# An audio tower with a mixture of experts on one Trainium2 core: range flag and branch in front of the last norm product, last feature sums as router products in PSUM, router weights spread by row-tile products

### Which function is being tuned?

```
a = x W1 + b1;  up = down = 0
8 times:  up = relu(a + shift_right(up) W2 + b2);  down = relu(a + shift_left(down) W2 + b2)
h = relu(x W3 + b3 + shift_right(up) W4 + b4 + shift_left(down) W4 + b4)
xn = layernorm(h);  q, k, v, and the gates i, f, o from xn
per token: M = f M + i v k^T;  n = f n + i k;  y = sigmoid(o) * (M q) / max(|n q|, 1e-6)
h = h + rmsnorm(y) * norm_scale
xb = layernorm(h)
feat = mean of xb over the 64 sequences            # 256 tokens x 64 channels
w = softmax(feat Wr + br)                          # one weight for each token and each of 8 experts
per expert e: z = relu(bn2(relu(bn1(xb W1_e + b1_e)) W2_e + b2_e)) Wo_e + bo_e
out = h + sum over e of w_e * z_e
```

### What does the change do?

1. The range work moves. VectorE's maxima (range_parted) come in turn 8, after the norm products of that turn; TensorE's transpose comes at the start of turn 9, ahead of step 5; VectorE's reduction and flag (range_check) follow its rms add in turn 9.
2. In turn 9, y is multiplied on VectorE and no longer on POOL.
3. Step 6 moves on TensorE from behind the centring products to behind the rms products, and on ScalarE to behind the exponentials of the rms norm.
4. On VectorE the last group's two norm products move behind the branch (b["xn2_last"]). On TensorE the branch still stands behind step 7, which follows the variance products.
5. POOL no longer sums the last group into feat. TensorE adds XN2 of that group straight to the logits in PSUM: eight products, four pieces of the group by two halves of the tokens.
6. The softmax takes both halves of the tokens in each instruction. Its last multiply writes wn four times over, 32 columns apart; two transposes put that into QB[3], one copy makes wt with the eight experts' rows at partitions 0, 32, 64 and 96.
7. The spread is made by eight products of 8 rows of wt with a pattern of ones and zeros (pick, built on VectorE in turn 9), one row group for each expert pair, once for either order of the halves. VectorE copies one order to WM[0] and ScalarE the other to WM[1], both from PSUM.
8. TensorE's order is l1(7), l3(0), bias_out, l3(1) and on, and VectorE's copy BOW stands between weigh(2) and weigh(3).

What is left of the diff after this cut are declarations, semaphore names, the waits of the plain form, and the lines that only disappear.

```diff
@@ tiles @@
         WM = [AT[:, 0:4, 0:T], AT[:, 4:8, 0:T]]
+        WM_BY_PAIR = AT[:, :, 0:T].rearrange("p (v j) c -> p j v c", v=2)
-        wb = NN[:, :].rearrange("p (t c) -> p t c", t=2)
+        wn = M[:, 0:2 * P].rearrange("p (t j r) -> p t j r", t=2, r=32)
-        wt = Q[0:E, 0:T]
+        wt = Q[:, 0:T]
...
@@ gpsimd: turn @@
+                last_late = it == G + 1 and not plain
-                if late:
+                if late and not last_late:
                     for h in range(2):
                         pool.wait_ge(s["rr_out"], 2 * l + h + 1)
...
-                if late:
+                if late and gl < G - 1:
                     for n in range(SB):
...
-            turn(G + 1, False, True)
...
             plain_pass(pool, plain_turn, clear_feat)
+            nc.gpsimd.memset(M[:, 0:2 * P], 0.0).then_inc(b["wn_cleared"], 1)
@@ scalar: turn, after the exponentials of rr_out (from behind sq2_out) @@
+                if last_late:
+                    act.wait_ge(s["oe_out"], 2 * G)
+                    ahead_step(6)
@@ scalar: behind plain_pass @@
+            act.wait_ge(b["nmx"], 1)
+            nc.scalar.activation(wx, wx, ACT.Exp).then_inc(b["ex"], 1)
+            act.wait_ge(b["w_mm"], 1)
+            nc.scalar.activation(WM_BY_PAIR[:, 2:4], QBALL[:, 1024:2048].rearrange("p (j v c) -> p j v c", j=2, v=2),
+                                 ACT.Identity).then_inc(b["ws_out"], 1)
@@ tensor: turn @@
                 if last_late:
+                    pe.wait_ge(range_max, 1)
+                    pe.wait_ge(s["den_sq"], 2 * G - 1)
+                    pe.transpose(QB[0][0:1, 0:P], wide_f[:, 0:1], ident[:, :]).then_inc(range_mm, 1)
                     ahead_step(5)
...
                         same_half(QB[2 + h], mean_mat, SQL[:, hs(h)], s["rms_mm"])
+                if last_late:
+                    ahead_step(6)
...
                         center(QB[2 + h], h, hh(gl, h), s["l2c_mm"])
-                if last_late:
-                    ahead_step(6)
@@ tensor: behind turn(G + 1) @@
-            pe.wait_ge(range_max, 1)
-            pe.transpose(QB[0][0:1, 0:P], wide_f[:, 0:1], ident[:, :]).then_inc(range_mm, 1)
             ahead_step(7)
...
             plain_pass(pe, turn, wait_cleared, ahead_step)
-            pe.wait_ge(s["feat_out"], SB * G)
+            pe.wait_ge(s["feat_out"], SB * (G - 1))
+            pe.wait_ge(wide_ready, 1)
+            pe.wait_ge(s["den_sq"], 2 * G)
             for t in range(2):
-                pe.matmul(QB[t][:, 0:E], feat[:, P * t:P * t + P], wr[:, :], start=True, stop=False)
-                pe.matmul(QB[t][:, 0:E], ones_row[:, :], br_row[:, :], start=False, stop=True)\
-                    .then_inc(b["lg_mm"], 1)
+                pe.matmul(QB[t][:, 0:E], ones_row[:, :], br_row[:, :], start=True, stop=False)
+                pe.matmul(QB[t][:, 0:E], feat[:, P * t:P * t + P], wr[:, :], start=False, stop=False)
+            for n in range(SB):
+                pe.wait_ge(b["xn2_last"], n // 2 + 1)
+                for t in range(2):
+                    o = (G - 1) * PC + T * n + P * t
+                    mm = pe.matmul(QB[t][:, 0:E], XN2[:, o:o + P], wr[:, :], start=False, stop=(n == SB - 1))
...
+            pe.wait_ge(b["wn"], 1)
             for t in range(2):
-                pe.wait_ge(b["wb"], t + 1)
-                for p in range(EP):
-                    mm = pe.matmul(TB[p][:, P * t:P * t + P], wb[:, t, P * p:P * p + P], ident[:, :],
+                mm = pe.transpose(QB[3][:, P * t:P * t + P], wn[:, t, :, :].rearrange("p j r -> p (j r)"), ident[:, :])
+            mm.then_inc(b["wt_mm"], 1)
+            pe.wait_ge(b["wt_out"], 1)
+            pe.wait_ge(pick_ready, 5)
+            for v in range(2):
+                for j in range(EP):
+                    mm = pe.matmul(QB[j][:, T * v:T * v + T], pick[32 * j:32 * j + E, D * v:D * v + P], wt[32 * j:32 * j + E, :],
                                    start=True, stop=True)
             mm.then_inc(b["w_mm"], 1)
...
             def bias_out():
-                pe.wait_ge(b["wt_out"], 1)
+                pe.wait_ge(b["w_out"], 1)
+                pe.wait_ge(b["ws_out"], 1)
...
             l1(N_AHEAD)
+            l3(0)
             bias_out()
-            for t in range(N_AHEAD - 1):
+            for t in range(1, N_AHEAD - 1):
                 l3(t)
@@ vector: turn @@
+                if last_late:
+                    for e in range(2):
+                        nc.vector.tensor_reduce(pick_col[:, e:e + 1], ident[:, e:e + 103:34], AX_X, ALU.add).then_inc(pick_ready, 1)
+                    dve.wait_ge(pick_ready, 2)
+                    for i in range(3):
+                        nc.vector.tensor_copy(pick[:, D * i:D * i + D], pick_col[:, i % 2:i % 2 + 1].to_broadcast([P, D]))\
+                            .then_inc(pick_ready, 1)
+                    range_check()
+                    for h in range(2):
+                        dve.wait_ge(s["rr_out"], 2 * l + h + 1)
+                        nc.vector.tensor_tensor(RSL[:, hs(h)], HR[:, hs(h)], RSL[:, hs(h)], ALU.mult).then_inc(s["y_out"], 1)
...
-                if late:
+                if late and gl < G - 1:
                     for h in range(2):
                         dve.wait_ge(s["rs2_out"], 2 * l + h + 1)
...
+                if last:
+                    range_parted()
@@ vector: behind plain_pass @@
+            for h in range(2):
+                dve.wait_ge(s["rs2_out"], 2 * G - 1 + h)
+                nc.vector.tensor_tensor(xn2(G - 1, h), hh(G - 1, h), RSL[:, hs(h)], ALU.mult).then_inc(b["xn2_last"], 1)
+            dve.wait_ge(b["wn_cleared"], 1)
+            lg = QBALL[:, 0:1024].rearrange("p (t c) -> p t c", t=2)[:, :, 0:E]
+            dve.wait_ge(b["lg_mm"], 2)
+            nc.vector.tensor_reduce(wmx, lg, AX_X, ALU.max).then_inc(b["mx"], 1)
...
+            nc.vector.tensor_tensor(wn[:, :, :, 0:E], wx.unsqueeze(2).to_broadcast([P, 2, EP, E]),
+                                    wrc.unsqueeze(2).unsqueeze(3).to_broadcast([P, 2, EP, E]), ALU.mult).then_inc(b["wn"], 1)
+            dve.wait_ge(b["wt_mm"], 1)
+            nc.vector.tensor_copy(wt, QB[3][:, 0:T]).then_inc(b["wt_out"], 1)
             dve.wait_ge(b["w_mm"], 1)
+            nc.vector.tensor_copy(WM_BY_PAIR[:, 0:2], QBALL[:, 0:1024].rearrange("p (j v c) -> p j v c", j=2, v=2))                .then_inc(b["w_out"], 1)
...
             for t in range(2 * EP):
+                if t == 2:
+                    dve.wait_ge(b["ws_out"], 1)
                 weigh(t)
-                if t == 1:
+                if t == 2:
                     dve.wait_ge(b["bo_mm"], 1)
```

More of the change, by code:

```diff
@@ L152, in build @@
         TB = [TBALL[:, 512 * j:512 * j + 512] for j in range(4)]
-        QB = [ctx.enter_context(nc.psum_tensor(f"QB{j}", [P, 512], F32)) for j in range(4)]
+        QBALL = ctx.enter_context(nc.psum_tensor("QB", [P, 2048], F32))
+        QB = [QBALL[:, 512 * j:512 * j + 512] for j in range(4)]
         U3 = U[:, :].rearrange("p (n c) -> p n c", c=UW)
@@ L1044, in _ @@
                                    start=True, stop=True)
             mm.then_inc(b["w_mm"], 1)
-            for t in range(2):
-                mm = pe.transpose(QB[2][0:E, P * t:P * t + P], wn[:, t, :], ident[:, :])
-            mm.then_inc(b["wt_mm"], 1)
-            pe.wait_ge(b["w_out"], 1)
             def bias_out():
-                pe.wait_ge(b["wt_out"], 1)
+                pe.wait_ge(b["w_out"], 1)
+                pe.wait_ge(b["ws_out"], 1)
                 pe.wait_ge(folded, 3)
-                pe.matmul(QB[3][:, 0:T], bo_w[:, :], wt, start=True, stop=False)
+                pe.matmul(QB[3][:, 0:T], bo_w[:, :], wt[0:E, :], start=True, stop=False)
@@ L1084, in _ @@
             N_T = 2 * EP * G
+            pe.wait_ge(ahead["h2"], 2 * N_AHEAD)
             l1(N_AHEAD)
+            l3(0)
             bias_out()
-            for t in range(N_AHEAD - 1):
+            for t in range(1, N_AHEAD - 1):
                 l3(t)
@@ L1184, in turn @@
                 gm, ga, gl = (it - G, a - G, l - G) if plain else (it, a, l)
+                last = it == G and not plain
+                last_late = it == G + 1 and not plain
                 if plain:
@@ L1398, in _ @@
             dve.wait_ge(b["w_out"], 1)
-            nc.vector.tensor_copy(WM[1][half[1], :, :], WM[0][half[0], :, :]).then_inc(b["ws_out"], 1)
-            dve.wait_ge(b["ws_out"], 2)
             def weigh(t):
```

89 lines of the change are left out of this document (38 added, 51 removed).

### Where does the old version spend its time?

The page is one execution under the profiler, slowest core; times in us unless marked ns, Lnnn a source line. Parts: engine busy times, 40 slices in busy tenths (PEclk is TensorE's granted clock), DMA queues, the critical chain, the costliest instruction groups (busy, mean ns, idle before and its releaser), DMA issues.

```text
span 654.9 us, 11761 instructions
## 1 busy us (share of the span) xinstructions
PE 594.1 (91%) x4715; PEld 231.9 (35%) x4715; DVE 438.4 (67%) x742; ACT 343.4 (52%) x609; POOL 128.8 (20%) x145
## 2 busy tenths in 40 slices
PE   7889898999999999999999999786479999999995
PEld 5233342344334334334334334342323333333331
DVE  2335864893895895894795794782277767676765
ACT  1237352854845845845845846965213444444441
POOL 9100020132113113113113113242220101010100
PEclk8999996989999999989999989997579999999998
DMA  1300000000000000000000000000002121212122
GB/s 41 87 3 2 1 3 0 1 2 3 2 1 3 2 1 4 0 2 5 1 0 2 1 1 2 0 1 1 6 2 33 17 33 17 35 18 33 17 33 33
DMA packets 37433, 7.29 MB, mean 11 GB/s; under 512 B 36405, under 2 KB 36701, under 8 KB 37373
## 3 DMA queue, kind: packets, MB, share of 16 engines
q1 hardware_dynamic: 36301, 5.72, 5.1%
q0 software_dynamic: 768, 0.69, 0.4%
q10 hardware_dynamic: 304, 0.07, 0.0%
HBM read 2.26 MB, written 4.19 MB: 10 GB/s over the span
## 4 chain that ended last, share of the span: by engine, by line
PE 73%; DVE 18%; issue 4%; ACT 3%; POOL 1%; POOLq 0%; DVEq 0%
PE TB L731 14%; PE TB L721 9%; PE QB L1079 7%; PE QB L754 6%; PE TB L848 6%; PE QB L781 5%; PE TB L856 4%; DVE M L1241 3%; PE QB L774 3%; PE TB L829 3%; PE QB L856 2%; PE TB L781 2%; DVE E L1412 2%; PE QB L798 2%; DVE XC_IS L1422 2%
## 5 line engine op out<-in xcount | busy, mean ns | idle before, releaser
L479 ACT ACTIVATE U<-TB 128x512 f32<-128x512 f32 x128 | 69.5, 596 | 135.1 <-PE TB L721 135.1
L731 PE MATMUL TB<-U,w2T 64*64 64x512 f32 x896 | 130.4, 618 | 8.6 <-ACT U L479 4.7
L694 ACT ACTIVATE E<-TB,bn_t 128x512 f32<-128x512 f32 x114 | 72.1, 683 | 95.5 <-PE TB L848 95.5
L1123 DVE TENSOR_SCALAR U<-TB 128x512 f32<-128x512 f32 x128 | 82.0, 683 | 57.5 <-PE TB L721 57.5
L721 PE MATMUL TB<-X,w_in 6*128 6x512 f32 x512 | 74.0, 648 | 2.1 <-DVE fw L1355 0.9
L848 PE MATMUL TB<-XN,fw 64*64 64x512 f32 x512 | 69.6, 605 | 1.2 <-DVE AT L1394 0.9
L731 PEld LDWEIGHTS TB<-U,w2T 64*64 64x64 f32 x896 | 43.8, 136 | 67.1 <-issue 30.1
L1079 PE MATMUL QB<-E,fwo 64*64 64x512 f32 x240 | 63.2, 598 | 4.1 <-DVE XC_IS L1422 3.5
L1079 PE MATMUL QB<-E,fwo_sw 64*64 64x512 f32 x240 | 62.4, 598 | 0.0
L1412 DVE SCALAR_TENSOR_TENSOR E<-TB,t_neg,AT 128x512 f32<-128x512 f32 x56 | 39.5, 747 | 29.8 <-PE TB L856 29.8
L754 PE MATMUL QB<-XC_IS,wproj 64*64 64x512 f32 x384 | 56.5, 606 | 2.9 <-ACT LI L582 2.7
(11 more groups left out here) (218 smaller groups left out, 918.7 us busy)
## 6 DMA issues: line engine op xcount, KB each, us to landing
result<-V SPq DMA_DIRECT2D x64, 64.0 KB, 1.8
X<-in_x SPq DMA_DIRECT2D x32, 8.0 KB
XN<-in_ffn_v SPq DMA_DIRECT2D x2, 256.0 KB, 4.3
XN<-in_ffn_g SPq DMA_DIRECT2D x2, 256.0 KB, 4.7
fw<-in_ffn_W POOLq DMA_DIRECT2D x2, 128.0 KB, 2.9
fw<-in_ffn_W POOLq DMA_DIRECT2D x2, 64.0 KB, 2.6
fwo<-in_ffn_Wo POOLq DMA_DIRECT2D x2, 64.0 KB, 2.3
fwo_sw<-in_ffn_Wo POOLq DMA_DIRECT2D x2, 64.0 KB, 2.3
```

The source lines that it names most:

```text
L479: nc.scalar.activation(U3[:, 2 * j:2 * j + 2, 1:T + 1], rowsof(TB[j][:, :]), ACT.Relu)\
L694: nc.scalar.activation(H1[t % 2][:, k, :], TB[k][:, :], ACT.Relu, bias=bn_t[:, 0, t % EP:t % EP + 1]).then_inc(b["h1"], 1)
L731: pe.matmul(TB[j][half[r ^ (j % 2)], :], w2T[half[r], D * r:D * r + D], U3[half[r], 2 * j:2 * j + 2, 2 * down:2 * down + T], start=True, s ...
L1123: nc.vector.tensor_scalar(U3[:, 2 * j:2 * j + 2, 1:T + 1], rowsof(TB[j][:, :]), 0.0, None, ALU.max)\
```

### How fast was the old version?

| | |
|---|---|
| median of 3 runs | 651.35 us (648.98 to 654.53) |
| the profiled execution | 656.66 us, its span 654.9 us |
| TensorE matmul / weight load busy | 594.1 us (91%) / 231.9 us (35%) |
| VectorE / ScalarE / POOL busy | 438.4 us (67%) / 343.4 us (52%) / 128.8 us (20%) |
| TensorE's mean granted clock | 0.95 |

### Did it help?

Faster: a run takes 1.2% less time than it did.

The changed kernel takes 645.22 us in the median of five executions (643.82 to 645.48), the kernel before, beside it, 652.43 (648.98 to 654.65): a ratio of 0.988, 95% interval 0.984 to 0.992. It is 7.2 us faster; 6.9 were forecast.

What follows compares the result with a forecast made beforehand. TensorE's matmuls bound the expert stage; the whole change lies in the seam before it. 5.67 up to the copy plus 1.2 behind it made 6.9 us less: 644.4 us, own case 642 to 647, range 639.5 to 650.

Steps and rivals of the forecast that it cites:

- Before the branch: Last norm up to TensorE's branch: centring near 450.3 at the upper clock, flag load 453.35, branch 454.25.
- The branch: TensorE's branch ahead of the router products: its 3573 ns stay, first router product 8.95 us earlier, VectorE's norm products covered.
- The last sums as products: Router products on TensorE: eight more cost 4.16 us at the lower clock, so the reduce comes 4.79 earlier.
- I keep the lower clock: Assumption that the router products run at the lower clock, as TensorE idles nearly four us before them; upper saves 3.1.
- Rival 2: TensorE's branch stalls less or router products run warm: 10 to 10.4 us less, about 641; chance 0.13.
- Softmax and spread: From the softmax's reduce to the copy of the weights: 1.36 to TensorE, then 3.63, copy 5.67 us earlier.
- The 1.07 a round: Each of the spread's two rounds of products takes 1.07 us, taken from the input product's pace.
- rival 1: Spread's weight loads go alone, centring runs at lower clock, bias products gain nothing: 2.95 us instead of 6.9, 648.4; chance 0.24.
- From the copy to the loop: From the copy of the weights to the last product before the expert loop: 17.85 us against 17.81, less 1.2.
- I take 1.2: Gain in us, between 0 and 2.3, from the upper clock returning within the bias products.
- nothing is won if the clock stays low: From the weights' copy to the expert loop at the lower clock: 17.85 us against 17.81 before.
- Rival 3: The clock stays low from centring into the expert loop, making it slower: 652.7 at 12 us of low loop; chance 0.05.

Runs made afterwards that it cites:

- the straight list: Changed kernel with TensorE's instructions behind the branch standing twice, first where these inputs pass without a jump: branch 92 ns, seam 34.78 us against 39.60.
- sums_pool: Changed kernel with POOL summing the last group into feat again and four router products on TensorE: seam 37.48 us against 39.60.
- after_again: The changed kernel itself, timed a second time: median 643.77 us, ratio 0.989 to the kernel before, seam 40.08 us.
- bias_first: Changed kernel with TensorE's bias products right behind the first layer of set 7, ahead of the third layer of set 0: seam 36.32 us against 39.60.
- step6_late: Changed kernel with expert step 6 again behind the centring products on TensorE and behind the squares on ScalarE: seam 44.37 us against 39.60.
- page: Changed kernel with twelve never executed products at the head of TensorE's plain body, moving later instructions on in the list: seam 39.09 us against 39.60.
- fall_5: The straight list alone on the changed kernel, run again and timed: median 641.24 us, ratio 0.984 to the kernel before, seam 34.94 us.
- after: The changed kernel as first measured and profiled: median 645.22 us, ratio 0.988 to the kernel before, seam 39.60 us.
- y_pool: Changed kernel with turn 9's multiplication of y back on POOL, ahead of POOL's branch: seam 40.03 us against 39.60.
- fall_bias3: Changed kernel with the straight list, bias products first, and VectorE's bias copy behind the fourth weighing: median 638.31 us, ratio 0.979 to the kernel before.

### Why was the prediction right?

**What bounds the seam.** Right: nothing but the seam changed, and undoing the early branch loses 5.5 of 8.0.

**Before the branch.** Centring 4.77 after the first rms add, 5.11 forecast; upper clock, two equal HH adds as said. The seven small instructions took 0.9 and not 1.5, so y waited for ScalarE's exponential instead of them. The flag load came at 7.4 where 8.2 was forecast: 0.34 from centring, the other 0.5 because I put the load 0.6 after step 7's first product, as before, and with the flag long there it follows the last variance product's issue. Moving step 6 was priced as nothing more than a clock kept up and squares not held up; the run shows it as worth 4.5 at the branch, because in the old place its products and activations stand ahead of the variance products and the logarithms. The instants I took had that in them; the reason I gave was too small.

**The branch.** Right: 3573 forecast and found, and the straight list shows that it is the jump. That it came out to the nanosecond is luck: the row lay between 3350 and 3913 in the eight profiles of the changed kernel and its variants that keep it. VectorE's norm products were covered, as said.

**The last sums as products.** Here a step failed: "I keep the lower clock". The upper one lasted into the seventh of the twelve (to about 453.8), so they took 5.32 with the hole and not 6.34, and 4.3 without it. TensorE had stood still for 2.82 ahead of them, less than the "nearly four us" of the forecast, and was still at 1.00 as they began. Rival 2 had 3.1 for warm products; 2.1 of it came, and the hole, which I had not seen coming, took half of that back. The reduce came 6.66 earlier, not 4.79. That this part costs time was right: undone in sums_pool, the reduce comes 2.4 earlier.

**Softmax and spread.** From reduce to TensorE 1.35 (1.36 forecast), the spread's products 2.13 (2.1 and 0.3 to drain), all to the copy 3.36 (3.63). No row shows the 0.3 for the spread, and it did not come on top. The 1.07 a round isn't in the earlier trace rows as it stands (1.14 there), but the two rounds took about that. So the cheap spots of the spread were cheap, and centring ran at the upper clock: rival 1 falls, except for its last part, the bias products.

**From the copy to the loop.** The second failed step, the other way: "I take 1.2" for a clock that comes back within the bias products. It came back 0.5 before they ended (about 470.9); 17.61 against 17.81 before, so 0.2, and in after_again 17.93, so nothing. And "nothing is won if the clock stays low" hid a cost: with the bias products first it was 14.8 (bias_first).

**Sum.** 0.8 more from the flag, 1.0 more from the products and 0.3 from the spread, 1.0 less behind the copy: 8.0 of seam for 6.9, and 7.2 of median. That the median came within 0.3 of the forecast is partly luck: two terms were off by about 1.0 in opposite directions, and 0.8 of the seam's gain isn't in the median, which stays open. Rival 3 did not come in the changed kernel; of its two signs, step6_late has centring at the lower clock, and page and fall_5 have a loop that runs at 0.50 for its first 6 us.

### What carries over to other kernels?

Look for a taken branch on the critical engine: it cost 3.35 to 3.91 us here, with an instruction packet in it, and the remedy is to let the usual case go straight on, not only to branch earlier; the exit jump then costs something where the program ends. A piece of work beside a stall is free only while the stall is there: the same sums were worth -2.1 with the jump and +3.0 without. When an order of instructions on the critical engine is changed, ask who waits for each result, since the bias products put behind one set of the third layer cost 2.8, beside a gain of 8.

### What did the hardware show that I had not expected?

Shortly behind a jump TensorE can stand still a second time, for up to 1.05 us in the middle of equal products, with no semaphore in play; it went when the place in the list moved, and in both runs that have it it ended 2.4 us after an instruction packet. The same jump took 3573, 3630, 3350 and 3913 ns (after, bias_first, y_pool, after_again). And POOL beside VectorE slows the weighings too: in the changed kernel the pair of weigh(2) took 1.41, the pair of weigh(3) 2.42 beside POOL's adds; in fall_bias3, where weigh(3) runs ahead of those adds, it took 1.41 too:

```profile
466.03 1.41 DVE L1447 SCALAR_TENSOR_TENSOR U<-U,t_neg,AT 128x512 f32<-128x512 f32 x2
...
471.74 2.42 DVE L1447 SCALAR_TENSOR_TENSOR K<-K,t_neg,AT 128x512 f32<-128x512 f32 x2
...
471.90 3.40 POOL L472 TENSOR_TENSOR SQ<-HH,LF_UT 128x512 f32<-128x512 f32 x2 [25.55 <-DVE LF_UT L1470]
```
